# Attention scores on two halves of TensorE with float32r parts, three banks for maxima and four for scores

## The chip, the cores and the metric

The kernel runs on one core of a Trainium2 chip. The metric is the device time of one execution in microseconds (us), given as the median of three runs. The profile comes from one further execution with the hardware profiler on. PSUM, the memory that TensorE writes its products to, has eight banks of 512 float32 columns on 128 partitions; every tile called a bank below is one of them.

## What is computed

The input x is (2, 1024, 256). A block with attention stands between two expert layers of half weight:

```python
x = x + 0.5 * ffn(layernorm(x), Wg, w1, w2)
x = x + attention(layernorm(x), Wq, Wk, Wv, Wo)
x = x + 0.5 * ffn(layernorm(x), Wg, w1, w2)

def attention(x, Wq, Wk, Wv, Wo):          # 16 heads, 4 key heads, 16 columns each
    q, k = rope(heads(x @ Wq)), rope(heads(x @ Wk))
    v = heads(x @ Wv)
    k, v = repeat(k, 4), repeat(v, 4)
    scores = q @ k.T / sqrt(16)
    scores = scores + slopes[h] * minimum(pos_k - pos_q, 0)
    scores = where(pos_k > pos_q, -inf, scores)
    return merge(softmax(scores) @ v) @ Wo
```

The change touches the attention alone, so both expert layers stay as they are.

## The kernel before

The kernel is written in blocks that follow each other, with a barrier of all engines between two: the first expert layer, `project`, `attend`, `project_out`, the second expert layer. Within a block each engine has a program of its own, in the order in which it is written, and engines wait for each other by semaphores.

`project` works on four chunks of 512 tokens. TensorE multiplies with float32r operands (float32 rounded by the engine), each split into a high part and a rest, so that three products make one exact one. VectorE multiplies the results with the tables of the rotary encoding (`p_terms`, L1015), GpSimd adds them up (`p_rot`), and then each of q and k is split into three bfloat16 parts (`p_parts`): ScalarE casts, VectorE subtracts (L1021), ScalarE casts again, and the third part is a subtraction too, on GpSimd for q and on VectorE for k (`leave_second`, L803). SyncE's queue stores the parts to DRAM (L842), q first and then k for each chunk. After the second chunk, which ends the first batch, it issues the load of one group into `kt` and `qt` (`load_parts`, L1050 and L1053), and then the stores of the last two chunks.

The product of q and k is one bfloat16 matmul per tile: the parts are laid out below each other, six combinations of 16 rows make 96 rows, 2 more rows hold the shift of the softmax, and 6 the linear bias (constant rows, L827 and L828). A head's rows are thus 104 (`KROWS`).

`attend` works on eight groups, one for each batch and key head, with four query heads each. A group needs two passes over the scores. The first has queries on partitions: TensorE makes `a_mscore` (L1242, three banks), VectorE takes the maximum of each row (L1370). The second has keys on partitions and the negative maximum in the shift rows: TensorE makes `a_score` (L1258, two banks), ScalarE takes the exponential (L1355) into `a_probs`. TensorE then multiplies these with the values, the four heads in four quarters of its columns, so that one round of L1278 does four heads (`a_oT`, two banks). One bank, `a_misc`, is for transposes. Both passes go over the lower triangle in 12 pieces of 512, 384, 256 or 128 columns for each head, so there are 48 units for either pass. Eight of the 12 pieces end on the diagonal: there a second product of 128 columns, of the identity with a table of large negative numbers, adds the mask (L1246 and L1261).

The maxima of the next group run ahead between the exponents of this one. A planner (`found_by`, L1148) sets where: it gives each piece a cost by its columns and spreads the maxima by it; the order of their pieces is `MAX_ORDER`. A value round follows the four heads of the next piece. The engines' group loops are hardware loops. Before the first group the maxima of group 0 run alone, then its shifts are transposed, copied and sent into `qt` by two transfers (L1183).

Of the kernel before, what the change touches and what calls it, by code (L numbers as in the profile page):

```python
# [703 lines left out]
PARTS = 3  # L704
MEETS = [PARTS - s for s in range(PARTS)]
PROWS = sum(MEETS) * HD
SHIFT_ROWS, ALIBI_ROWS = 2, 6
KROWS = PROWS + SHIFT_ROWS + ALIBI_ROWS


def project(nc, X, x_dram, Wq, Wk, Wv, consts, held, q_dram, k_dram, qt, kt, v_all):
# [8 lines left out]
    with ExitStack() as ctx:  # L720
# [15 lines left out]
        identf, identb, future = held  # L736
# [16 lines left out]
        HALVES = (2, 1)  # L753
        terms = [sb(f"p_terms{i}", [P, 2 * n, CHUNK], F32) for i, n in enumerate(HALVES)]
        rot = [[sb(f"p_rot{i}{c}", [P, n, CHUNK], F32) for c in range(2)] for i, n in enumerate(HALVES)]
        parts = [[sb(f"p_parts{i}{c}", [P, PARTS, n, CHUNK], BF16) for c in range(2)]
# [24 lines left out]
        s_p0 = sem("p_part0")  # L781
        s_r1 = sem("p_rest1")
        s_p1 = sem("p_part1")

        s_p2 = [sem(f"p_part2{i}") for i in range(2)]
# [12 lines left out]
        scratch = (q_dram, k_dram)  # L798
        def leave_second(eng, c, i):

            m = rows[i]
            eng.wait_ge(s_p1, 2 * c + i + 1)
            eng.tensor_tensor(parts[i][c % 2][0:m, 2, :, :], rot[i][c % 2][0:m, :, :],  # L803
                              parts[i][c % 2][0:m, 1, :, :], ALU.subtract).then_inc(s_p2[i], 1)
# [4 lines left out]
        def _(sp):  # L809
# [6 lines left out]
            load_x(1)  # L816
            for w, cols, at in ((Wq, slice(0, NQ), 0), (Wk, slice(0, NK), NQ), (Wk, slice(0, KH), NQ + NK),
                                (Wv, slice(0, NK), V0)):
                sp.dma_start(wraw[:, :, at:at + cols.stop],
                             w.rearrange("(k p) n -> p k n", p=P)[:, :, cols]).then_inc(s_w, 16)  # L820
# [4 lines left out]
            sp.dma_start(identb[:, :], consts["identb"]).then_inc(s_load, 16)  # L825
            sp.dma_start(future[:, :], consts["future"]).then_inc(s_load, 16)
            sp.dma_start(kt[PROWS:KROWS, :, :], consts["key_rows"]).then_inc(s_load, 16)  # L827
            sp.dma_start(qt[PROWS:KROWS, :, :], consts["query_rows"]).then_inc(s_load, 16)  # L828
            for c in range(CHUNKS):
                b, t0 = c * CHUNK // SEQ, c * CHUNK % SEQ  # L830
                for i in range(2):
                    sp.wait_ge(s_p0, 2 * c + i + 1)
                    sp.wait_ge(s_p1, 2 * c + i + 1)
                    sp.wait_ge(s_p2[i], c + 1)
                    dst = scratch[i][b, :, :, :, :, t0:t0 + CHUNK]
                    if i == 0:
                        dst = dst.rearrange("m e j h t -> (j h) (m e) t")
                        src = parts[i][c % 2][:, :, :, :].rearrange("p m e t -> p (m e) t")
                    else:
                        dst = dst.rearrange("m e j h t -> (e j h) m t")  # L840
                        src = parts[i][c % 2][0:NK, :, 0, :]
                    sp.dma_start(dst, src).then_inc(s_store[i][c % 2], 16)  # L842
                if (c + 1) * CHUNK == SEQ:

                    for i in range(2):
                        for n in range(2):
                            sp.wait_ge(s_store[i][n], 16 * (c + 1) // 2)
                    load_parts(sp, q_dram, k_dram, qt, kt, 0, 1, s_load)
            for i in range(2):
                for n in range(2):  # L850
                    sp.wait_ge(s_store[i][n], 16 * CHUNKS // 2)
            sp.wait_ge(s_load, 16 * (4 + PARTS + sum(MEETS)))

        @block.gpsimd
        def _(pool):
            for c in range(CHUNKS):
                for i in range(2):
                    m = rows[i]
                    pool.wait_ge(s_terms, after(TERMS, c, i))
                    if c >= 2:  # L860

                        pool.wait_ge(s_p1, 2 * (c - 2) + i + 1)
                        pool.wait_ge(s_p2[i], c - 1)
# [3 lines left out]
                if c:  # L867
                    leave_second(pool, c - 1, 0)
            leave_second(pool, CHUNKS - 1, 0)
# [50 lines left out]
        def _(act):  # L920
            root(act, veps, sd, s_var, s_sd, 0)
# [13 lines left out]
            def part(c, i, n):  # L935
                m = rows[i]
                if n == 0:
                    act.wait_ge(s_rot, after(ROTS, c, i))
                    if c >= 2:

                        act.wait_ge(s_store[i][c % 2], 16 * (c // 2))
                else:
                    act.wait_ge(s_r1, 2 * c + i + 1)
                act.copy(parts[i][c % 2][0:m, n, :, :], rot[i][c % 2][0:m, :, :]).then_inc((s_p0, s_p1)[n], 1)
# [12 lines left out]
            for c in range(CHUNKS + 1):  # L957

                if c:
                    part(c - 1, 0, 0)  # L960
                if c + 1 < CHUNKS:
                    split_chunk(c + 1)
                if c:
                    part(c - 1, 0, 1)
                    part(c - 1, 1, 0)
# [3 lines left out]
                if c:  # L969
                    part(c - 1, 1, 1)  # L970
# [4 lines left out]
        def _(dve):  # L975
# [13 lines left out]
            normalise_group(0)  # L989
            dve.wait_ge(s_whi, 2)  # L990
# [13 lines left out]
            dve.wait_ge(s_const, 16)  # L1004

# [12 lines left out]
            def leave_first(c, i):  # L1018
                m = rows[i]
                dve.wait_ge(s_p0, 2 * c + i + 1)  # L1020
                dve.tensor_tensor(rot[i][c % 2][0:m, :, :], rot[i][c % 2][0:m, :, :], parts[i][c % 2][0:m, 0, :, :],  # L1021
                                  ALU.subtract).then_inc(s_r1, 1)

            for c in range(CHUNKS + 1):
                if c < CHUNKS:
                    terms_of(c, 0)
                if c:
                    leave_first(c - 1, 0)
# [4 lines left out]
                if c:  # L1033
                    leave_first(c - 1, 1)
                if c + 2 < CHUNKS:
                    normalise_group(c + 2)
                if c:
                    leave_second(dve, c - 1, 1)


def load_parts(sp, q_dram, k_dram, qt, kt, first, last, loaded):


    b = first // KV_HEADS
    groups = slice(first % KV_HEADS, (last - 1) % KV_HEADS + 1)
    heads = slice(groups.start * GROUP, groups.stop * GROUP)
    row = 0
    for part, meets in enumerate(MEETS):
        n = meets * HD
        sp.dma_start(kt[row:row + n, first:last, :],  # L1050
                     k_dram[b, 0:meets, :, :, groups].rearrange("m e j h t -> (m e j) h t")).then_inc(loaded, 16)
        for m in range(meets):
            sp.dma_start(qt[row + m * HD:row + (m + 1) * HD, first * GROUP:last * GROUP, :],  # L1053
                         q_dram[b, part, :, :, heads].rearrange("e j h t -> (e j) h t")).then_inc(loaded, 16)
        row += n
# [3 lines left out]

MAX_PIECES = [(i, c * BANK, min(BANK, (i + 1) * P - c * BANK))  # L1060
              for i in range(QT_TILES) for c in range(2) if (i + 1) * P > c * BANK]
EXP_PIECES = [(j, max(j * P, c * BANK), BANK * (c + 1) - max(j * P, c * BANK))
              for j in range(QT_TILES) for c in range(2) if BANK * (c + 1) > j * P]
PIECES = len(MAX_PIECES)

MAX_ORDER = (4, 5, 8, 1, 9, 11, 10, 0, 3, 6, 7, 2)

STEPS = GROUP * PIECES  # L1070

# [551 lines left out]
```

## Time and profile before

| | us |
|---|---|
| median of three runs | 1028.14 (1027.17 to 1028.6) |
| the profiled execution | 1030.52 |
| its span, first to last instruction | 1028.7 |
| first expert layer | 0 to 306.2 |
| `project` | 306.2 to 378.4 |
| `attend` up to the first exponent | 378.4 to 410.4 |
| `attend`, eight groups | 410.4 to 699.7 |
| `project_out` | 699.7 to 721.9 |
| second expert layer | 721.9 to 1028.7 |

Times in the rows are in us from the start of the span, and the profiled execution's own time is 1.8 longer than its span. PE is TensorE's matmuls, PEld its weight loads, DVE VectorE, ACT ScalarE, POOL GpSimd and SPq SyncE's queue of transfers. The durations of PE in the profile overlap, since matmuls are pipelined: the pace of TensorE is the distance of two starts. The groups of `attend` start at 410.4, 451.3, 488.6, 524.4, 560.1, 595.9, 631.6 and 665.1. The mean granted TensorE clock over the span was 0.93 of full speed.

### The profile page before, as it was taken

How to read it: one execution, taken by the hardware profiler on the slowest of the kernel's cores; microseconds unless marked ns; L12 is line 12 of the kernel's file. 1: busy time of each engine (PE TensorE's matmuls, PEld its weight loads, DVE VectorE, ACT ScalarE, POOL GpSimd, SP SyncE). 2: the span in 40 equal slices, each digit the busy share in tenths (PEclk: the TensorE clock that was granted, in tenths of full speed). 3: DMA queues.
4: the chain of work that ended last, by engine and by line, in shares of the span. 5: the costliest groups of instructions: out<-in, count | busy, mean ns of one | idle time of the engine just before them, and what ended most of it. 6: DMA issues, size and time to landing. Idle time of an engine off the chain costs nothing. (4 is left out here: it accounts for less than half of the span.)

```text
span 1028.7 us, 19429 instructions
## 1 busy us (share of the span) xinstructions
PE 882.4 (86%) x6412; PEld 692.5 (67%) x6412; DVE 579.7 (56%) x1378; ACT 493.4 (48%) x1111; POOL 237.6 (23%) x198
## 2 busy tenths in 40 slices
PE   6289999999956837979999999888729999999994
PEld 6289999999954612433444344327718999999994
DVE  6744445554406868757777777505675444455540
ACT  6144444555413420746756666663715444445540
POOL 0124433344331530000000000000021444333423
PEclk9999999999987956989999999998558999999997
DMA  9215544444227188930000000000731455454414
GB/s 319 99 42 134 129 122 121 115 92 101 49 38 200 52 182 109 117 95 2 0 1 1 0 1 1 1 1 1 239 110 52 111 133 127 122 120 115 91 21 108
DMA packets 60887, 89.35 MB, mean 87 GB/s; under 512 B 8593, under 2 KB 53393, under 8 KB 60241
## 3 DMA queue, kind: packets, MB, share of 16 engines
q1 hardware_dynamic: 45488, 67.87, 24.1%
q0 software_dynamic: 15360, 20.98, 12.3%
q8 instruction: 22, 0.36, 0.2%
q14 instruction: 17, 0.13, 0.0%
HBM read 67.34 MB, written 26.21 MB: 91 GB/s over the span
## 5 line engine op out<-in xcount | busy, mean ns | idle before, releaser
L1355 ACT ACTIVATE a_probs<-a_score 128x512 f32<-128x512 f32 (+3 forms) x384 | 173.9, 490 | 135.6 <-PE a_score L1261 103.6
L1370 DVE TENSOR_REDUCE a_piecemax<-a_mscore 128x1 f32<-128x512 f32 (+3 forms) x384 | 193.4, 551 | 64.3 <-PE a_mscore L1246 32.9
L1242 PE MATMUL a_mscore<-kt,qt 104*128 (+3 forms) x384 | 128.7, 353 | 22.9 <-SPq L1187 16.9
L1258 PE MATMUL a_score<-qt,kt 104*128 (+3 forms) x384 | 127.5, 338 | 17.8 <-ACT a_probs L1355 7.3
L1258 PEld LDWEIGHTS a_score<-qt,kt 104*128 (+1 forms) x384 | 37.1, 97 | 109.3 <-ACT a_probs L1355 54.5
L668 DVE SCALAR_TENSOR_TENSOR hlo_a<-up_a,hhi_a 128x320 fp32r<-128x320 f32 x128 | 62.9, 491 | 75.8 <-ACT hhi_a L510 72.8
L668 DVE SCALAR_TENSOR_TENSOR hlo_b<-up_b,hhi_b 128x320 fp32r<-128x320 f32 x128 | 62.9, 491 | 75.7 <-ACT hhi_b L510 72.7
L322 POOL DMA_INDIRECT accumulated<-ysb_b,row_out_b x40 | 62.8, 1569 | 129.6 <-ACT ysb_b L518 105.0
L322 POOL DMA_INDIRECT accumulated<-ysb_a,row_out_a x40 | 62.6, 1566 | 129.8 <-ACT ysb_a L518 105.4
L433 PE MATMUL down_a<-w2hi_a,hhi_a 128*128 128x256 f32 x320 | 92.2, 288 | 0.0
L433 PE MATMUL down_b<-w2hi_b,hhi_b 128*128 128x256 f32 x320 | 92.2, 288 | 0.0
L433 PE MATMUL down_b<-w2hi_b,hlo_b 128*128 128x256 f32 x320 | 90.5, 283 | 0.0
L433 PE MATMUL down_a<-w2lo_a,hhi_a 128*128 128x256 f32 x320 | 90.5, 283 | 0.0
L433 PE MATMUL down_a<-w2hi_a,hlo_a 128*128 128x256 f32 x320 | 90.5, 283 | 0.0
L433 PE MATMUL down_b<-w2lo_b,hhi_b 128*128 128x256 f32 x320 | 90.5, 283 | 0.0
L1278 PE MATMUL a_oT<-a_probs,a_vg 128*32 128x512 f32 (+3 forms) x768 | 82.7, 504 | 0.0
L414 PE MATMUL up_a<-xthi_a,w1hi_a 128*128 128x320 f32 x256 | 80.3, 314 | 0.9 <-DVE xtlo_a L660 0.9
L414 PE MATMUL up_b<-xthi_b,w1hi_b 128*128 128x320 f32 x256 | 80.3, 314 | 0.9 <-DVE xtlo_b L660 0.9
L414 PE MATMUL up_a<-xtlo_a,w1hi_a 128*128 128x320 f32 x256 | 80.1, 313 | 0.0
L414 PE MATMUL up_a<-xthi_a,w1lo_a 128*128 128x320 f32 x256 | 80.0, 313 | 0.0
L414 PE MATMUL up_b<-xtlo_b,w1hi_b 128*128 128x320 f32 x256 | 80.0, 313 | 0.0
L414 PE MATMUL up_b<-xthi_b,w1lo_b 128*128 128x320 f32 x256 | 79.9, 312 | 0.0
(266 smaller groups left out, 1975.7 us busy)
## 6 DMA issues: line engine op xcount, KB each, us to landing
w1raw_a<-in_L_ffn_w SPq DMA_DIRECT2D x8, 1024.0 KB, 6.2
w2raw_a<-in_L_ffn_w SPq DMA_DIRECT2D x8, 1024.0 KB, 5.3
w1raw_b<-in_L_ffn_w SPq DMA_DIRECT2D x8, 1024.0 KB, 6.2
w2raw_b<-in_L_ffn_w SPq DMA_DIRECT2D x8, 1024.0 KB, 5.3
q_parts<-p_parts SPq DMA_DIRECT2D x4, 768.0 KB, 4.1
qt<-q_parts SPq DMA_DIRECT2D x6, 512.0 KB, 21.4
qt<-q_parts SPq DMA_DIRECT2D x6, 384.0 KB, 15.3
X<-in_L_attn_x SPq DMA_DIRECT2D x4, 512.0 KB, 6.5
```

Source lines behind the costliest of these rows:

```text
L322: pool.indirect_dma_start(out=acc[:, :], out_offset=bass.IndirectOffsetOnAxis(ap=row_out[:, e * ROWTILES + r:e * ROWTILES + r + 1], axis=0 ...
L414: mm = pe.matmul(o, w[:, k, f * P:(f + 1) * P], x[:, a:a + HALFCAP], start=(n == 0), stop=(n == 3 * KD - 1))
L433: mm = pe.matmul(o, h[:, f, r * P:(r + 1) * P], w[:, f, :], start=(n == 0), stop=(n == 3 * KF - 1))
L668: dve.scalar_tensor_tensor(hlo[:, f, a:a + HALFCAP], up[i % 4][:, 0:HALFCAP], 0.0, hhi[:, f, a:a + HALFCAP].bitcast(F32), ALU.max, ALU.sub ...
L1242: mm = pe.matmul(mscore[m % NM][:, 0:w], qt[:, n * GROUP + hh, i * P:(i + 1) * P], kt[:, n, k0:k0 + w], start=True, stop=True)
L1258: mm = pe.matmul(score[s % NS][:, 0:w], kt[:, n, j * P:(j + 1) * P], qt[:, n * GROUP + hh, q0:q0 + w], start=True, stop=True)
L1278: mm = pe.matmul(oT[2 * HD * hh:2 * HD * (hh + 1), q0:q0 + w], vg[:, j, :], probs[t % 2][hh][:, 0:w], start=(j == 0), stop=(j == (BANK * ( ...
L1355: act.activation(probs[t % 2][hh][:, 0:w], score[s % NS][:, 0:w], ACT.Exp).then_inc(expd, 1)
L1370: dve.tensor_reduce(piecemax[:, hh, t:t + 1], mscore[m % NM][:, 0:MAX_PIECES[t][2]], AX.X, ALU.max, negate=True).then_inc(reduced, 1)
```

## The change

q and k are split into two parts of float32r instead of three of bfloat16. Three combinations of 16 rows make 48, with 2 rows for the linear bias and 2 for the shift 52. That is less than half of TensorE's 128 rows, so the even heads lie in rows 0 to 51 and the odd ones in 64 to 115 (`LANES`), and a product names one half. Maxima use 50 of the rows. The third parts, `leave_second` and the second casts are gone.

In `attend` the eight banks are now three for maxima (`a_ring`, which the transposes of shifts and outputs use as well, in a fixed order of uses), four for scores and one for `a_oT`; `a_probs` has four buffers instead of two. Where a piece has 256 columns or fewer, two heads of one half share a bank, one ScalarE or VectorE instruction and, for scores, one product: 40 units for each pass. The mask is two products of 64 columns in the unit's own half (`hide_future`), out of a table `masks` that takes the place of `identb` and `future`. The planner is replaced by a fixed order: in each round r an even-half score unit, two maximum units of the next group (odd, then even) and an odd-half score unit; rounds 0 to 3 and 8 to 11 carry masks for both kinds, and rounds 4 to 7 for neither. Value rounds follow by hand, with none in rounds 3 and 11 and two in rounds 0 and 4. All groups are unrolled. `vg` has two buffers.

The constant rows come by one load into the `p_terms` buffers (`fixed`), are rounded on ScalarE and VectorE and placed by six transfers into `qt` and `kt`; VectorE waits for these (`s_placed`) before it writes `p_terms`. `load_group` loads one group by eight transfers (1.2 MB). Group 0 is issued after the second chunk's stores, group 1 after the third's, group 2 after the last's, group 3 at the start of `attend`, and group n+4 after the shifts of group n.

```diff
-PARTS = 3
-MEETS = [PARTS - s for s in range(PARTS)]
-PROWS = sum(MEETS) * HD
-SHIFT_ROWS, ALIBI_ROWS = 2, 6
+PARTS = 2
+PROWS = 3 * HD
+ALIBI_ROWS, SHIFT_ROWS = 2, 2
+MROWS = PROWS + ALIBI_ROWS
+KROWS = MROWS + SHIFT_ROWS
+LANES = (0, 64)
...
-            sp.dma_start(kt[PROWS:KROWS, :, :], consts["key_rows"]).then_inc(s_load, 16)
-            sp.dma_start(qt[PROWS:KROWS, :, :], consts["query_rows"]).then_inc(s_load, 16)
+            sp.wait_ge(s_rounded, 2)
+            for par, lane in enumerate(LANES):
+                rows = slice(par * 2 * PAIRS, (par + 1) * 2 * PAIRS)
+                for row, src in ((PROWS, fixed_hi), (PROWS + 1, fixed_lo)):
+                    sp.dma_start(qt[lane + row:lane + row + 1, :, :].bitcast(F32),
+                                 src[rows].bitcast(F32)).then_inc(s_placed, 16)
+                sp.dma_start(kt[lane + PROWS:lane + KROWS, :, :].bitcast(F32),
+                             fixed_hi[FIXED // 2:FIXED].bitcast(F32)).then_inc(s_placed, 16)
...
-                    load_parts(sp, q_dram, k_dram, qt, kt, 0, 1, s_load)
+                    load_group(sp, q_dram, k_dram, qt, kt, 0, loaded)
+                elif (c + 1) * CHUNK > SEQ:
+                    load_group(sp, q_dram, k_dram, qt, kt, c - 1, loaded)
...
             dve.wait_ge(s_const, 16)
+            dve.wait_ge(s_placed, 16 * 3 * PARITY)
...
-    NM, NS = 3, 2
+    RING, SCORES, NPROBS = 3, 4, 4
...
+            def hide_future(bank, at, w, kind, p, lane, done):
+                for half in range(2):
+                    cols = at + half * P // 2
...
+                    mm = pe.matmul(out, masks[lane:lane + P // 2, table:table + P],
+                                   ident if p is not None else ident.rearrange("p (h x) -> p h x", h=2),
+                                   start=False, stop=True, skip_group_check=True)
+                mm.then_inc(done, 1)
...
+            def exp_unit(n, r, x, par):
...
+                if k >= SCORES:
+                    pe.wait_ge(expd, k - SCORES + 1)
+                keys = kt[lane:lane + KROWS, n, j * P:(j + 1) * P]
...
+                    for x in range(EACH[r]):
+
+                        exp_unit(n, r, x, 0)
+                        if m < GROUPS:
+                            max_unit(m, r, x, 1)
+                            max_unit(m, r, x, 0)
+                        exp_unit(n, r, x, 1)
...
+                    if r == 0 and n:
+                        v_round(n - 1, NR - 2)
+                        v_round(n - 1, NR - 1)
+                    elif r == 4:
+                        v_round(n, 2)
+                        v_round(n, 3)
+                    elif r not in (0, 3, NR - 1):
+                        v_round(n, r - 1)
```

TensorE in a group of `attend`, a masked stretch and the first unmasked scores behind it, before. A row is line, operation, output and inputs, and the output's size:

```order
L1258 MATMUL a_score<-qt,kt 128x384
L1261 MATMUL a_score<-a_identb,a_future 128x128
L1242 MATMUL a_mscore<-kt,qt 128x512
L1246 MATMUL a_mscore<-a_future,a_identb 128x128
L1258 MATMUL a_score<-qt,kt 128x384
L1261 MATMUL a_score<-a_identb,a_future 128x128
L1278 MATMUL a_oT<-a_probs,a_vg 32x512 x4
L1258 MATMUL a_score<-qt,kt 128x512
L1242 MATMUL a_mscore<-kt,qt 128x512
L1246 MATMUL a_mscore<-a_future,a_identb 128x128
```

And now, a masked round (each product with its two masks), with the unmasked round 4 in the next piece:

```order
L1252 MATMUL a_score<-qt,kt 128x384
L1221 MATMUL a_score<-a_masks 128x64 x2
L1233 MATMUL a_ring<-kt,qt 128x384
L1221 MATMUL a_ring<-a_masks 128x64 x2
L1233 MATMUL a_ring<-kt,qt 128x384
L1221 MATMUL a_ring<-a_masks 128x64 x2
L1252 MATMUL a_score<-qt,kt 128x384
L1221 MATMUL a_score<-a_masks 128x64 x2
```

```order
L1252 MATMUL a_score<-qt,kt 128x512
L1233 MATMUL a_ring<-kt,qt 128x512 x2
L1252 MATMUL a_score<-qt,kt 128x512 x2
L1233 MATMUL a_ring<-kt,qt 128x512 x2
L1252 MATMUL a_score<-qt,kt 128x512
L1268 MATMUL a_oT<-a_probs,a_vg 32x256 x4
L1268 MATMUL a_oT<-a_probs,a_vg 32x128 x4
```

What was one mask behind a full-height product is now two short ones in a half, and the masks of both kinds stand in the same rounds; the unmasked rounds hold nothing but products and two value rounds.

SyncE's queue in the last part of `project`, before, from the stores of the second chunk on:

```order
L842 DMA q_parts<-p_parts 128x6x512
L842 DMA k_parts<-p_parts 64x3x512
L1050 DMA kt<-k_parts 48x1024
L1053 DMA qt<-q_parts 16x4096 x3
L1050 DMA kt<-k_parts 32x1024
L1053 DMA qt<-q_parts 16x4096 x2
L1050 DMA kt<-k_parts 16x1024
L1053 DMA qt<-q_parts 16x4096
L842 DMA q_parts<-p_parts 128x6x512
L842 DMA k_parts<-p_parts 64x3x512
```

And now, from the second half of the load of group 0 on (each load is twice the four rows that begin at L1048):

```order
L1048 DMA kt<-k_parts 32x1024
L1050 DMA kt<-k_parts 16x1024
L1052 DMA qt<-q_parts 32x1x2048
L1055 DMA qt<-q_parts 16x2048
L842 DMA q_parts<-p_parts 128x2x512
L842 DMA q_parts<-p_rot 128x2x512
L846 DMA k_parts<-p_parts 16x4x512
L846 DMA k_parts<-p_rot 16x4x512
L1048 DMA kt<-k_parts 32x1024
```

The stores of the third chunk, which stood behind one load and in front of the last stores, now have a second load behind them, and the last chunk's stores stand behind that.

## Rows read from the trace of the kernel before

**Rows 1.** Stages: window, us; busy us (instructions) of PE, PEld, DVE, ACT, POOL; clock, DMA, GB/s:

```profile
378.40:410.40 32.00, 25.09 (x97) 8.42 (x98) 27.78 (x63) 1.28 (x1) 0.83 (x4) 0.61 0.91 118
410.40:451.30 40.90, 33.85 (x255) 14.45 (x253) 25.85 (x56) 22.81 (x49) 0.24 (x1) 0.92 0.87 135
524.40:560.10 35.70, 34.15 (x266) 14.52 (x266) 26.31 (x57) 22.74 (x50) 0.47 (x2) 1.00 0.00 0
665.10:699.70 34.60, 27.19 (x194) 8.46 (x192) 2.03 (x6) 22.27 (x51) 0.24 (x1) 0.95 0.00 1
363.00:371.00 8.00, 0.00 (x0) 0.00 (x0) 5.80 (x4) 3.76 (x10) 5.23 (x4) 0.50 0.89 137
```

**Rows 2.** Groups by shape, 524.4 to 560.1, VectorE: busy us, mean ns | idle before:

```profile
L1370 DVE TENSOR_REDUCE a_piecemax<-a_mscore 128x1 f32<-128x512 f32 x24 | 15.6, 686 | 3.7 <-PE a_mscore L1242 3.0 <-PE a_mscore L1246 0.5
L1370 DVE TENSOR_REDUCE a_piecemax<-a_mscore 128x1 f32<-128x384 f32 x8 | 4.1, 555 | 2.2 <-PE a_mscore L1246 2.2
L1370 DVE TENSOR_REDUCE a_piecemax<-a_mscore 128x1 f32<-128x256 f32 x8 | 3.1, 417 | 0.6 <-PE a_mscore L1246 0.6
L1370 DVE TENSOR_REDUCE a_piecemax<-a_mscore 128x1 f32<-128x128 f32 x8 | 1.9, 282 | 1.4 <-PE a_mscore L1246 1.4
```

**Rows 3.** Single instructions of TensorE, 579 to 583.3: start us, duration us:

```profile
579.15 0.22 PE L1261 MATMUL a_score<-a_identb,a_future 128*128 128x128 bf16 x1
579.30 1.07 PE L1278 MATMUL a_oT<-a_probs,a_vg 128*32 128x512 f32 x8
580.30 0.39 PE L1258 MATMUL a_score<-qt,kt 104*128 x1
...
580.96 0.38 PE L1242 MATMUL a_mscore<-kt,qt 104*128 x1
581.46 0.39 PE L1258 MATMUL a_score<-qt,kt 104*128 x1
...
583.02 0.22 PE L1261 MATMUL a_score<-a_identb,a_future 128*128 128x128 bf16 x1
583.08 0.27 PE L1242 MATMUL a_mscore<-kt,qt 104*128 x1
```

**Rows 4.** Single instructions of TensorE, float32r products elsewhere:

```profile
327.38 0.39 PE L904 MATMUL p_half<-p_xtlo,p_whi 128*64 128x512 f32 x1
327.62 0.39 PE L904 MATMUL p_half<-p_xthi,p_wlo 128*64 128x512 f32 x1
...
327.98 0.28 PE L914 MATMUL p_v<-p_whi,p_xtlo 128*128 128x64 f32 x1
328.09 0.28 PE L914 MATMUL p_v<-p_whi,p_xthi 128*128 128x64 f32 x1
...
783.61 0.39 PE L414 MATMUL up_b<-xthi_b,w1hi_b 128*128 128x320 f32 x1
783.84 0.31 PE L414 MATMUL up_b<-xtlo_b,w1hi_b 128*128 128x320 f32 x1
783.99 0.31 PE L414 MATMUL up_b<-xthi_b,w1lo_b 128*128 128x320 f32 x1
```

**Rows 5.** Single issues of SyncE's queue, 362 to 376:

```profile
362.83 0.33 SPq L1050 DMA_DIRECT2D kt<-k_parts  x1
...
375.21 0.59 SPq L842 DMA_DIRECT2D k_parts<-p_parts  x1
```

**Rows 6.** Single instructions of VectorE in the projection:

```profile
323.39 2.48 DVE L1015 TENSOR_TENSOR p_terms<-p_half,p_tables 128x512 f32<-128x512 f32 x4 [1.42 <-PE p_half L904]
...
355.48 3.12 DVE L803 TENSOR_TENSOR p_parts<-p_rot,p_parts 64x512 bf16<-64x512 f32 x1 [0.69 <-ACT p_parts L944]
365.71 3.07 DVE L803 TENSOR_TENSOR p_parts<-p_rot,p_parts 64x512 bf16<-64x512 f32 x1 [0.68 <-ACT p_parts L944]
```

**Rows 7.** All DMA traffic from 321 to 336:

```profile
DMA packets 163, 0.67 MB, mean 45 GB/s; under 512 B 122, under 2 KB 148, under 8 KB 148
```

More of the change, by code:

```diff
@@ L735, in project @@
         NW = V0 + NK
-        identf, identb, future = held
+        identf, masks = held
         tables = sb("p_tables", [P, 4, SEQ], F32)
@@ L796, in after @@
             return c * sum(counts) + sum(counts[:i + 1])
[L798 to L804, printed above, removed]
+        fixed = terms[0][0:FIXED, 0:2, :]
+        fixed_hi = terms[0][0:FIXED, 2:4, :].bitcast(F32R)
+        fixed_lo = terms[1][0:PARITY * 2 * PAIRS, :, :].bitcast(F32R)
         block = ctx.enter_context(nc.Block())
@@ L829, in _ @@
             for c in range(CHUNKS):
                 b, t0 = c * CHUNK // SEQ, c * CHUNK % SEQ
[L831 to L842, printed above, removed]
+                for m, (made, buffers) in enumerate(((s_hi_part, parts), (s_lo_part, rot))):
+                    sp.wait_ge(made[0], c + 1)
+                    sp.dma_start(q_dram[b, m, :, :, :, t0:t0 + CHUNK].rearrange("e j h t -> (j h) e t"),
+                                 buffers[0][c % 2][:, :, :].bitcast(F32)).then_inc(s_store[0][c % 2], 16)
@@ L843, in _ @@
+                for m, (made, buffers) in enumerate(((s_hi_part, parts), (s_lo_part, rot))):
+                    sp.wait_ge(made[1], c + 1)
+                    sp.dma_start(k_dram[b, :, :, m, :, t0:t0 + CHUNK].rearrange("e j h t -> (e j) h t"),
+                                 buffers[1][c % 2][0:NK, 0, :].bitcast(F32)).then_inc(s_store[1][c % 2], 16)
                 if (c + 1) * CHUNK == SEQ:
@@ L1033, in _ @@
                 if c:
-                    leave_first(c - 1, 1)
+                    lo_part(c - 1, 1)
                 if c + 2 < CHUNKS:
                     normalise_group(c + 2)
[L1037 to L1055, printed above, removed]
@@ new lines, with maxima_of, ring_uses, maxima @@
+UPTO = [sum(EACH[:r]) for r in range(NR + 1)]
+UNITS = UPTO[NR]
+AHEAD = NR - 5
+MAX_ORDER = list(range(AHEAD, NR)) + list(range(AHEAD))
+TURN_LOW, TURN_HIGH, TURN_SHIFTS = 6, 2, 8
+def maxima_of(n, r):
+    return n + (2 if r >= AHEAD else 1)
+def ring_uses():
+    uses = []
+    def maxima(m, r):
+        if m < GROUPS:
+            uses.extend(("max", m, r, x, par) for x in range(EACH[r]) for par in (1, 0))
+    for r in MAX_ORDER:
+        maxima(0, r)
+    uses.append(("shifts", 0))
+    for r in range(AHEAD, NR):
+        maxima(1, r)
+    for n in range(GROUPS):
+        for r in range(NR):
+            maxima(maxima_of(n, r), r)
+            if r == TURN_HIGH and n:
+                uses.append(("out", n - 1, 1))
+            if r == TURN_LOW:
+                uses.append(("out", n, 0))
+            if r == TURN_SHIFTS and n + 1 < GROUPS:
+                uses.append(("shifts", n + 1))
+    uses.append(("out", GROUPS - 1, 1))
+    return {u: k for k, u in enumerate(uses)}
@@ new lines, in turn_out, with maxima @@
+            def turn_out(n, c):
+                use = USE["out", n, c]
+                pe.wait_ge(emptied, use - RING + 1)
+                pe.wait_ge(osb_ok, 2 * n + c + 1)
+                for i in range(BANK // P):
+                    mm = pe.transpose(ring[use % RING][:, i * P:(i + 1) * P], osb[:, c, i * P:(i + 1) * P],
+                                      identf[:, :])
+                mm.then_inc(turned, 1)
+            def maxima(m, r):
+                for x in range(EACH[r]):
+                    for par in (1, 0):
+                        max_unit(m, r, x, par)
```

582 lines of the change are left out of this document (277 added, 305 removed).

## The prediction, made before the changed kernel was run

> **What bounds the kernel now.** I read the stages first, then the costliest groups by shape in one steady stretch of attention, then single instructions there, then the queues ahead of it. The change touches the projection, attention and nothing of the two expert layers, so only 306.2 to 699.7 us counts.
>
> Attention's eight groups fill 410.4 to 699.7, 289.3 us. A steady group takes 35.7 us, in which TensorE is busy 34.2, VectorE 26.3 and ScalarE 22.7, at full clock [rows 1]. TensorE is the bound, but its busy figure overlaps. Its pace shows in starts: three products of 512 columns from 580.30 to 580.96 are 0.22 us each, a mask 0.06 (583.02 to 583.08), a 512-column value round 1.00 (579.30 to 580.30) plus 0.09 on entry (0.15 from 579.15 instead of 0.06) [rows 3]. A group has 36,864 score columns: 15.8 us. It has 64 masks: 3.8. Its value rounds, with 0.2 fixed and the rest by columns, are 6 x 1.09 + 2 x 0.86 + 2 x 0.65 + 2 x 0.42 = 10.4. With some 1.3 of transposes (an estimate: nine products and their entries) that is 31.3. The other 4.4 are waits of the kind between 580.96 and 581.46: 0.50 where a product needs 0.22 [rows 3]. There the next score has no bank, because ScalarE still holds both.
>
> **Score banks, part by part.** Four banks instead of two take that wait away: a unit now waits for the fourth one before it. I count all 4.4 us as gone and say below what is late next.
>
> **Masked rounds.** Eight of a group's twelve rounds carry masks, and now both kinds of products are masked in the same rounds. A unit there is one product and then two masks of 64 columns in the same half of TensorE, and the next unit, in the other half, stands behind the second mask. So the halves hardly overlap in these rounds. A float32r product of 512 columns takes 0.23 (327.38 to 327.62), and float32r weights set a pace of 0.11 where the product is short (327.98 to 328.09) [rows 4]. Where bf16 products of 120 columns are followed by float32r, the first takes 0.23 (783.61 to 783.84) instead of 0.15: 0.08 of weights lies bare [rows 4]. A 512-column unit is then between 0.23 + 2 x 0.03 = 0.29 (half of the 0.06 for half the columns, weights hidden) and 0.23 + 0.06 + 0.11 = 0.40 (second mask's weights and the next product's both bare). No row shows two halves, so I take the middle, 0.35. Per group: 16 units of 512 at 0.35, 16 of 384 at 0.29, 4 exponent units of two 256s in one product at 0.35, 4 maximum units of two 256 products at 0.41, and for 128 columns 4 at 0.23 and 4 at 0.39: 5.6 + 4.6 + 1.4 + 1.6 + 0.9 + 1.6 = 15.7. Before, products and masks of the same eight rounds were 15.8 + 3.8 less the 32 unmasked products at 0.22: 12.6. They get dearer by 3.1.
>
> The Trainium skill, "TensorE: Matmul & The Clock Gate", Part 3, The mechanism, says that weight loads overlap running matmuls where the row group differs, while matmuls issue strictly in order. By the first half a unit would be 0.29 and a group 2.9 us shorter; the second half is the reason why the order of masks costs anything. No run here shows either in two halves.
>
> **Unmasked rounds.** Four rounds of 8 products, halves taking turns: at 0.23 in pairs, 0.93 a round, 3.7 instead of 7.0. This saves 3.3.
>
> **Rest of TensorE.** Value rounds lose two entries and exits (10.0), transposes stay 1.3. TensorE's sum is 15.7 + 3.7 + 10.0 + 1.3 = 30.7.
>
> **What is late next.** In the four unmasked rounds VectorE is: sixteen reductions at 0.65 (15.6 over 24 [rows 2]) are 10.4. A group's VectorE time beyond reductions is 26.3 [rows 1] less 24.7 (the four rows of [rows 2]), 1.6, and nearly all of it falls into these rounds now. TensorE has 3.7 + 4.2 + 0.5 = 8.4 there. It waits 12.0 - 8.4 = 3.6, less the two banks that VectorE can still be behind (1.3): 2.3. A group is 30.7 + 2.3 = 33.0. The third ring bank is shared with the transposes, which is inside these figures. Eight fewer fixed parts each on VectorE and ScalarE lie beside TensorE and are worth nothing except in the last group.
>
> **The groups' sum.** First group 35 (the clock was 0.92 there and it is 40.9 now [rows 1]), five at 33, the seventh 29 (five rounds without maxima), the last 26.5: ScalarE's 22.3 busy [rows 1] and 4.2 for start and end, since with four banks it need not wait for TensorE in 34.6. The sum is 35 + 165 + 29 + 26.5 = 255.5 against 289.3: -33.8. At 0.29 a unit it is -55, at 0.40 -15.
>
> **Projection.** Two things work against each other, and a queue decides.
>
> First, the constant rows. Before, 0.64 MB of them went to sixteen neighbouring partitions of two tensors, taking the whole window 321 to 336 at 45 GB/s, with little traffic beside it [rows 7], and nobody waited. Now 0.5 MB goes to rows 48 to 51 of each half, out of buffers that the first products (p_terms) overwrite, so VectorE waits for the landing. Behind the tables and the inputs (321, and 1.5 more for two new loads) 0.5 MB at 45 GB/s is 11.6 us, landing at 336 instead of a start at 323.4 [rows 6]: +12.6. The bounds are +7 (both halves side by side without gaps) and +19 (one after the other). The Trainium skill, "SBUF — State Buffer", Door 1: The DMA port swizzle, gives four neighbouring partitions one port of 27 GB/s. By that 256 KB for each of two ports is an estimate of 9.7 us side by side or 19.4 in turn, which would put the landing at 334 to 344. The rate of 45 GB/s over two such groups agrees.
>
> Second, two parts instead of three. The third part's subtractions held VectorE 3.1 us at 355.48 and at 365.71 [rows 6], about 3 ahead of chunk 2, and the last chunk's second cast and subtraction some 4.5: together -13.7. The last part is ready near 374 as before (375.2 [rows 5]).
>
> Third, SP's queue. Before, one group's load stood ahead of the last stores (issued from 362.83, stores to 375.21 [rows 5]). Now chunk 1 is stored 5.4 later (+12.6, less the 3 ahead of chunk 2 and the 3.1 at 355.48, less part of a cast), and two groups' loads of 1.2 MB stand ahead of the last stores, which the barrier waits for. At the 137 GB/s of 363 to 371 [rows 1] a load is 8.6; I take 6, since half of its rows are spread over 32 partitions instead of 16, and 3.7 for a chunk's stores. Load from 369 to 375, stores to 378.6, load to 384.6, stores to 388, landing at 390: attention's barrier falls 11 after 378.4 [rows 1]. Bounds are +4 and +16. Maxima of the first group then run as before, VectorE's 24 us, with their loads already there; the shifts now pass float32r and two transfers: +1.
>
> **Sum against the profiled execution.** -33.8 + 11 + 1 = -21.8: a span of 1028.7 - 21.8 = 1006.9. The profiled execution took 1030.5, 2.4 above the median of 1028.1, so the median forecast is 1028.1 - 21.8 = 1006.
>
> **Rivals.** *Faster: weights load ahead into the other half.* A masked unit is 0.29, groups are 30, and with the projection at +4 it comes to 1028 - 55 + 4 = 977. For it: the four column quarters of the value product do start together in this kernel (a round of eight in 1.07 us busy [rows 3]). Against: at 783.61 a load did lie bare.
>
> *Slower: the halves take turns and each float32r load lies bare.* A unit above 0.41 turns the balance, since each 0.01 is 48 x 8 units, 3.6 us in all, and the forecast has 21.8 to lose. At 0.43 and with unmasked products one by one at 0.23 (no pairs: +3.7 a group, of which VectorE hides 3.6) a group is 37: 1028 - 1 + 12 = 1039. For it: [rows 4] at 783.61, and masks that pin a half. Against: one load would have to bare more than 0.11.
>
> *Slower by the clock.* In the maxima alone before 410.4 the granted clock averaged 0.61 of full with TensorE busy 25.1 of 32.0, and in the last group, 27.2 of 34.6 busy, 0.95 [rows 1]. Half-filled products could fall to 1.2 GHz. Then a unit is above 0.5 and the time is over 1060. I give it little, as TensorE waits less than in the last group.
>
> *No gain in attention because the waits of 4.4 were not the banks.* Then groups stay near 35.7 and the queue of the projection shows: 1030 to 1035. I count it with the slower ones.
>
> **How the numbers follow.** Forecast (985 to 1026) 0.55; faster rival 0.17; slower ones 0.22, of them the clock 0.04; 0.06 remain for 1026 to 1030, within the 0.2% that a measurement can tell. Faster 0.72, same 0.06, slower 0.22. The range 976 to 1038 leaves out about 2 in 10 at its ends.
>
> **What would show it.** In the profile after: steady groups of 33 us; starts of masked 512 units 0.35 apart; unmasked products in pairs within 0.25; VectorE back to back in those four rounds; the first p_terms near 336 with a DMA named ahead of it; attention's first reduction near 390. Wrong would be groups over 36, a granted clock under 0.9 in them, or a projection that ends before 380.

## The result, and the profile after

The changed kernel takes 979.55 us (median of 4, 978.95 to 982.59) where the kernel before took 1028.37 on the same chip: a ratio of 0.953, 95% interval 0.951 to 0.955. The forecast was 1006 with a range of 976 to 1038. The direction held and the time lies just inside the range, but the gain is 48.8 us where 22 were forecast, so more than half of it was not forecast.

The profiled execution has a span of 980.5 (1028.7 before). Its stages, in the columns of [rows 1], with the projection first, the maxima alone, the first group, a steady group and the last two together:

```profile
305.50:393.60 88.10, 43.30 (x224) 33.96 (x224) 43.17 (x103) 24.57 (x56) 19.16 (x12) 0.73 0.58 158
393.60:429.10 35.50, 32.86 (x149) 20.47 (x149) 32.57 (x62) 1.28 (x1) 1.17 (x4) 0.50 0.42 84
429.10:459.40 30.30, 29.36 (x271) 14.63 (x271) 24.54 (x47) 20.55 (x42) 0.00 (x0) 0.87 0.08 22
516.60:545.20 28.60, 27.61 (x291) 13.84 (x289) 24.63 (x50) 20.32 (x44) 0.29 (x1) 1.00 0.23 56
602.40:652.90 50.50, 47.23 (x451) 21.68 (x449) 17.93 (x39) 40.15 (x86) 0.29 (x1) 1.00 0.01 2
```

A steady group takes 28.6 instead of 35.7 [rows 1] at the same clock, and VectorE's 24.6 are now nearer to it than before. The whole difference by stage, read from the ends of the stages of both traces:

| stage | before | after | measured | forecast |
|---|---|---|---|---|
| end of the projection | 378.4 | 393.6 | +15.2 | +11 |
| attention up to the first exponent | 32.0 | 35.5 | +3.5 | +1 |
| eight groups | 289.3 | 223.8 | -65.5 | -33.8 |
| output projection | 22.2 | 20.8 | -1.4 | 0 |
| second expert layer | 306.8 | 306.8 | 0 | 0 |
| sum | 1028.7 | 980.5 | -48.2 | -21.8 |

Single instructions of TensorE, with starts as in [rows 3], in a masked round of 512 columns and further on in one of 384:

```profile
516.37 0.50 PE L1233 MATMUL a_ring<-kt,qt 50*128 50x512 f32 x1
516.38 0.50 PE L1252 MATMUL a_score<-qt,kt 52*128 52x512 f32 x1
516.71 0.20 PE L1221 MATMUL a_ring<-a_masks 64*128 64x64 bf16 x1
516.72 0.20 PE L1221 MATMUL a_score<-a_masks 64*128 64x64 bf16 x1
516.75 0.19 PE L1221 MATMUL a_ring<-a_masks 64*128 64x64 bf16 x1
516.76 0.19 PE L1221 MATMUL a_score<-a_masks 64*128 64x64 bf16 x1
516.78 0.48 PE L1252 MATMUL a_score<-qt,kt 52*128 52x512 f32 x1
516.79 0.48 PE L1233 MATMUL a_ring<-kt,qt 50*128 50x512 f32 x1
...
539.40 0.44 PE L1252 MATMUL a_score<-qt,kt 52*128 52x384 f32 x1
...
541.07 1.07 PE L1268 MATMUL a_oT<-a_probs,a_vg 128*32 128x512 f32 x8
```

This is where the gain is. The two products start 0.01 apart, their four masks follow together, and the next pair starts 0.40 after the first (516.38 to 516.78). In the program each unit is a product and its two masks, one unit behind the other, so one of these two products has started ahead of the two masks that stand before it. By these starts each half works off its own units, side by side with the other. A round of eight 384-column units takes 1.67 (539.40 to 541.07), a wait included; the forecast had 8 x 0.29 = 2.3.

The Trainium skill, "TensorE: Matmul & The Clock Gate", Part 3, The mechanism, says that matmuls keep the program's order in start and end. The starts at 516.37 to 516.72 do not agree with that across the two halves, and the measurement decides.

VectorE, groups by shape in the same steady group (columns as [rows 2]): the idle time ahead of the 512-column reductions has gone from 3.7 [rows 2] to 0.7.

```profile
L1377 DVE TENSOR_REDUCE a_piecemax<-a_ring 128x1 f32<-128x512 f32 x25 | 15.6, 683 | 0.7 <-PE a_ring L1221 0.4 <-PE a_ring L1233 0.3
```

The projection and what follows it, from the timelines of VectorE and of SyncE's queue, and from that queue's waits (us, times, longest):

```profile
337.85 2.48 DVE L1017 TENSOR_TENSOR p_terms<-p_half,p_tables 128x512 f32<-128x512 f32 x4 [10.99 <-DMA kt<-p_terms]
...
419.81 6.81 DVE L1377 TENSOR_REDUCE a_piecemax<-a_ring 128x1 f32<-128x512 f32 x12 [0.44 <-PE a_ring L1233]
426.74 2.14 DVE L1373 TENSOR_REDUCE a_piecemax<-a_ring 128x2 f32<-128x512 f32 x4
```

```profile
378.26 0.67 SPq L1048 DMA_DIRECT2D kt<-k_parts  x1
...
385.06 0.77 SPq L846 DMA_DIRECT2D k_parts<-p_rot  x1
385.87 0.59 SPq L1048 DMA_DIRECT2D kt<-k_parts  x1
...
389.77 0.58 SPq L1055 DMA_DIRECT2D qt<-q_parts  x1
```

```profile
SPq L858 <- DMA k_parts<-p_rot: 2.7, 1, 2.7
```

VectorE's first `p_terms` stands at 337.85 behind 11 us of waiting for the placed constant rows; it was 323.39 [rows 6]. The last stores are issued until 385.8 behind the load of group 1, the load of group 2 is issued behind them until 390.4, and SyncE then waits another 2.7 for the stores. Ahead of the first exponent VectorE does 16 reductions for group 1 (9.0 us from 419.81).

This execution's projection is the longest of six that have it unchanged. In the runs below with one half, with units in runs, without masks, with two score banks and with four banks for maxima it ends between 388.7 and 391.5, and the first `p_terms` stands between 334.6 and 337.5.

### The profile page after: what moved, and what is told of

Same layout as the page of the kernel before. It is cut to its first block and busy times, and to the rows that moved or that the text cites. A ratio compares the mean times of both kernels' runs of the same rounds, so it can differ in the third digit from the quotient of the medians.

```text
span 980.5 us, 18082 instructions
## 1 busy us (share of the span) xinstructions
PE 841.7 (86%) x6604; PEld 701.8 (72%) x6604; DVE 561.0 (57%) x1304; ACT 469.2 (48%) x1040; POOL 227.9 (23%) x186
## 5 line engine op out<-in xcount | busy, mean ns | idle before, releaser
L1233 PE MATMUL a_ring<-kt,qt 50*128 50x512 f32 (+3 forms) x384 | 141.4, 462 | 24.9 <-PEq L725 18.2
L1351 ACT ACTIVATE a_probs<-a_score 128x512 f32<-128x512 f32 (+1 forms) x256 | 126.8, 584 | 63.4 <-PE a_score L1221 48.0
L1377 DVE TENSOR_REDUCE a_piecemax<-a_ring 128x1 f32<-128x512 f32 (+1 forms) x256 | 150.4, 650 | 10.1 <-PE a_ring L1221 6.8
L1233 PEld LDWEIGHTS a_ring<-kt,qt 50*128 50x128 f32 x384 | 72.0, 208 | 49.2 <-DVE a_piecemax L1377 22.6
L1252 PE MATMUL a_score<-qt,kt 52*128 52x512 f32 (+1 forms) x256 | 99.0, 464 | 0.2 <-ACT a_probs L1348 0.2
L1268 PE MATMUL a_oT<-a_probs,a_vg 128*32 128x512 f32 (+3 forms) x768 | 79.6, 501 | 0.2 <-ACT a_probs L1348 0.2
```

The lines of the kernel that those rows point to most:

```text
L1233: mm = pe.matmul(bank[:, at * w:(at + 1) * w], qt[lane:lane + MROWS, 2 * m + q, i * P:(i + 1) * P], kt[lane:lane + MROWS, m, k0:k0 + w], s ...
L1252: mm = pe.matmul(bank[:, 0:w], keys, qt[lane:lane + KROWS, 2 * n + p, q0:q0 + w], start=True, stop=True, skip_group_check=True)
L1268: mm = pe.matmul(oT[2 * HD * hh:2 * HD * (hh + 1), q0 - c * BANK:q0 - c * BANK + w], vg[:, n % 2, j, :], probs[r % NPROBS][:, hh, 0:w], st ...
L1351: act.activation(to[:, p, par, :], score[k % SCORES][:, 0:w], ACT.Exp).then_inc(expd, 1)
L1377: dve.tensor_reduce(piecemax[:, par, p, i:i + 1, k0 // BANK], ring[use % RING][:, 0:w], AX.X, ALU.max, negate=True).then_inc(emptied, 1)
```

## The experiments

Ratios are against runs of the kernel before on the same chip, with 95% intervals.

### One half for all scores

```diff
-                p, lane, use = EXP_UNITS[r][x], LANES[par], USE["max", m, r, x, par]
+                p, lane, use = EXP_UNITS[r][x], LANES[0], USE["max", m, r, x, par]
...
-                p, lane, k = EXP_UNITS[r][x], LANES[par], PARITY * (exp_count(n, r, x) - 1) + par
+                p, lane, k = EXP_UNITS[r][x], LANES[0], PARITY * (exp_count(n, r, x) - 1) + par
```

> The units of the odd heads read the rows of the even half, masks too, so that all products of the scores use one half of TensorE (the odd heads' scores are then those of the even heads). Theory A, the halves work side by side: a 512-column unit with its masks takes 0.40 in its half, and two of them in both halves 0.40 too (starts 516.38 and 516.78). In one half the masked units add up, 9.3 to 18.6 us a group, and the unmasked ones from 3.8 to 7.4: steady groups of 37 to 38, the whole 1035 to 1050. Theory B, only the weights of the other half are hidden and products go in turn: a unit costs the bare weights of some 0.1 more, 48 units, groups of 33, the whole about 1015. Theory C, the gain is due to the banks and the joined units: groups stay at 28.6, the whole 980 to 985.

Measured: 1227.84, ratio 1.196 (1.192 to 1.199). Stages of it, a whole group, a stretch in which the clock had risen and most of the last group, and single instructions of TensorE in the second stretch:

```profile
556.60:624.20 67.60, 67.60 (x290) 36.60 (x289) 26.93 (x48) 22.93 (x42) 0.29 (x1) 0.50 0.09 19
533.00:539.80 6.80, 6.80 (x49) 3.68 (x49) 4.83 (x8) 4.19 (x8) 0.00 (x0) 1.00 0.02 4
871.00:895.60 24.60, 24.60 (x197) 11.50 (x196) 1.36 (x4) 19.75 (x43) 0.00 (x0) 1.00 0.01 1
```

```profile
536.60 0.48 PE L1233 MATMUL a_ring<-kt,qt 50*128 50x512 f32 x1
536.92 0.23 PE L1221 MATMUL a_ring<-a_masks 64*128 64x64 bf16 x2
536.99 0.47 PE L1233 MATMUL a_ring<-kt,qt 50*128 50x512 f32 x1
537.31 0.23 PE L1221 MATMUL a_ring<-a_masks 64*128 64x64 bf16 x2
537.38 0.48 PE L1252 MATMUL a_score<-qt,kt 52*128 52x512 f32 x1
```

At full clock a unit alone in its half has a pace of 0.39 (536.60, 536.99, 537.38), and in the changed kernel a pair in two halves has 0.40: the second half's unit adds 0.01. That is theory A's size, and it rules out C; B would need 0.58 for the pair (two units of 0.29). No theory had the time right. The granted clock was 0.50 in the maxima alone, as in the changed kernel, and here it hardly rose behind them: it averaged 0.53 from 429 to 871, with TensorE busy throughout. It did rise for the last group, which uses one half too. A steady group in one half at full clock can only be estimated: 33.8, half of the 67.6, if TensorE alone sets its pace. That is 5.2 above the 28.6 of two halves, less than the 37 to 38 of theory A.

### Units of one half in runs

```diff
-                    for x in range(EACH[r]):
-
-                        exp_unit(n, r, x, 0)
-                        if m < GROUPS:
-                            max_unit(m, r, x, 1)
-                            max_unit(m, r, x, 0)
-                        exp_unit(n, r, x, 1)
+                    for par in (1, 0):
+                        for x in range(EACH[r]):
+                            exp_unit(n, r, x, par)
+                            if m < GROUPS:
+                                max_unit(m, r, x, par)
...
```

> All units of a round for the odd half first, then all for the even half, on TensorE, VectorE and ScalarE alike, so that a unit's neighbour in the program is mostly of the same half. If each half of TensorE takes its instructions from a queue of its own that reaches past a run of units, a pair of masked units stays near 0.40 and groups at 28.6 to 29.5: 980 to 988. If only neighbours overlap and TensorE starts its instructions otherwise in the order of the program, the masked rounds cost nearly double, 9.3 to some 16, and groups come to 34 to 36: 1020 to 1040.

Measured: 1039.32, ratio 1.012 (1.009 to 1.015). Stages, TensorE in a round of 384 columns around the change from the odd to the even half, and ScalarE and VectorE ahead of it:

```profile
500.80:534.30 33.50, 32.90 (x290) 17.72 (x289) 25.27 (x49) 21.16 (x43) 0.29 (x1) 1.00 0.18 37
607.60:654.80 47.20, 46.82 (x290) 24.24 (x289) 26.17 (x49) 21.97 (x43) 0.29 (x1) 0.65 0.01 2
```

```profile
504.13 0.42 PE L1236 MATMUL a_ring<-kt,qt 50*128 50x384 f32 x1
504.40 0.23 PE L1224 MATMUL a_ring<-a_masks 64*128 64x64 bf16 x2
504.47 0.42 PE L1255 MATMUL a_score<-qt,kt 52*128 52x384 f32 x1
504.73 0.23 PE L1224 MATMUL a_score<-a_masks 64*128 64x64 bf16 x2
504.78 0.44 PE L1255 MATMUL a_score<-qt,kt 52*128 52x384 f32 x1
504.80 0.42 PE L1236 MATMUL a_ring<-kt,qt 50*128 50x384 f32 x1
```

```profile
501.15 2.67 DVE L1378 TENSOR_REDUCE a_piecemax<-a_ring 128x1 f32<-128x512 f32 x4
502.70 0.60 ACT L1352 ACTIVATE a_probs<-a_score 128x512 f32<-128x512 f32 x1
```

Within a run the units have the pace of one half, 0.34 (504.13, 504.47). Only where the half changes does a pair start together (504.78 and 504.80). The first even score did not start at 504.47 beside the odd one, two units ahead of it, although ScalarE had emptied all score banks of the round before by 503.3, and VectorE all its maxima by 503.8. So the overlap reached the neighbour in the program and not past it. At full clock a group is 33.5, close to the second expectation (34 to 36), 4.9 more than with halves taking turns. So of the 7.1 that a steady group won over the kernel before (35.7 to 28.6), 4.9 hang on the halves taking turns. The rest of the loss is mostly the clock: the group at 607.6 does the same work at 0.65 and takes 47.2.

### No masks

```diff
-                if k0 + w == (i + 1) * P:
+                if False:
...
-                if q0 == j * P:
+                if False:
```

> The masks are left out, so keys ahead of the query are not hidden. In a pair of units the masks and their weights are 0.17 to 0.20 of 0.40, with 24 pairs some 4.5 us of TensorE a group. If TensorE sets the pace of the masked rounds, groups fall from 28.6 until VectorE (24.6 busy) is late everywhere: 25.5 to 26.5, the whole 957 to 965. If VectorE or ScalarE set it, groups stay at 28 to 28.6: 975 to 980.

Measured: 971.64, ratio 0.946 (0.940 to 0.952), span 966.8; a steady group:

```profile
508.30:535.40 27.10, 25.26 (x195) 11.45 (x196) 24.63 (x49) 20.03 (x44) 0.29 (x1) 1.00 0.29 58
```

Between the two expectations: the masks are worth 1.5 of a steady group and not 4.5, and VectorE's 24.6 of 27.1 are then the nearest limit. TensorE's own waits for it are 1.2 here, where the changed kernel has 0.6. TensorE and VectorE are nearly balanced in the changed kernel.

### Two score banks

```diff
-    RING, SCORES, NPROBS = 3, 4, 4
+    RING, SCORES, NPROBS = 3, 2, 4
```

> Two score banks in place of four, all else as in the changed kernel. If a score that finds no free bank holds TensorE as before the change, which the prediction put at 4.4 us a group, groups come to 33: 1010 to 1020, or more, since a pair takes TensorE 0.40 now and ScalarE needs 0.52 for its unit. If two banks were enough, 980 to 984.

Measured: 1035.44, ratio 1.008 (1.005 to 1.011). The first two steady groups:

```profile
459.20:491.20 32.00, 28.34 (x291) 14.52 (x289) 25.36 (x49) 21.16 (x43) 0.29 (x1) 1.00 0.19 40
491.20:525.30 34.10, 30.86 (x291) 15.39 (x289) 25.33 (x48) 21.22 (x42) 0.29 (x1) 0.90 0.18 37
```

Two score banks fewer cost 3.4 a steady group at full clock (32.0 for 28.6), somewhat less than the 4.4 that the forecast put down to the wait for a score bank. The other steady groups take 34.2 to 34.4, with a granted clock that falls below full in each of them. The last group takes 45.3 at 0.62 (25.2 at 1.00 in the changed kernel), more than a third of the whole loss, and the time is past the 1010 to 1020 that was expected. With two score banks the whole gains nothing over the kernel before.

### The projection's two waits

The constant rows in buffers of their own, and `p_terms` no longer waiting:

```diff
-        fixed_hi = terms[0][0:FIXED, 2:4, :].bitcast(F32R)
-        fixed_lo = terms[1][0:PARITY * 2 * PAIRS, :, :].bitcast(F32R)
+        own = sb("p_fixed", [FIXED, 2, 2, CHUNK], F32)
+        fixed_hi = own[:, 0, :, :].bitcast(F32R)
+        fixed_lo = own[0:PARITY * 2 * PAIRS, 1, :, :].bitcast(F32R)
...
+            sp.wait_ge(s_placed, 16 * 3 * PARITY)
...
-            dve.wait_ge(s_placed, 16 * 3 * PARITY)
```

> The rounded constant rows get 8 KB a partition of their own, so VectorE's first p_terms no longer waits for their placing; SyncE waits for it at the end of the projection instead. Theory: the wait of 11.0 us ahead of 337.85 is on the path, since the chunks follow each other on VectorE, so the last parts are ready near 368 instead of 379 and the barrier falls 9 to 11 earlier: 968 to 971. Rival: the stores and loads in SyncE's queue and the placing itself share the transfers' rate and end only 3 to 5 earlier: 974 to 977.

The loads of groups 1 and 2 at the start of the attention:

```diff
-                elif (c + 1) * CHUNK > SEQ:
-                    load_group(sp, q_dram, k_dram, qt, kt, c - 1, loaded)
...
-            load_group(sp, q_dram, k_dram, qt, kt, KV_HEADS - 1, loaded)
+            for n in range(1, KV_HEADS):
+                load_group(sp, q_dram, k_dram, qt, kt, n, loaded)
```

> The loads of groups 1 and 2 are issued at the start of the attention instead of ahead of and behind the last stores. Theory: the last chunk's stores go at 379 instead of 383, no load's issue stands behind them (8 issues took 4.5 us, until 390.4), and the barrier falls 7 to 9 earlier: 970 to 973. The maxima of group 0 need none of the moved loads. Rival: the stores land late because the load of group 0 is still being moved, and the barrier gains 3 or less: 976 to 979.

> Rows of their own and the stores first together. If the two waits stand one behind the other, their gains add up to 16 to 20: 960 to 964. If the transfers' rate is behind both, no more than the larger of the two: 968 to 971.

Measured: 972.32, 973.13 and 964.12; ratios 0.945 (0.943 to 0.948), 0.947 (0.944 to 0.951) and 0.939 (0.936 to 0.942). The projection as one stage, of own rows, of stores first, and of both:

```profile
306.00:382.80 76.80, 40.38 (x224) 31.82 (x224) 42.84 (x103) 24.47 (x56) 19.26 (x12) 0.74 0.67 181
```

```profile
305.00:384.20 79.20, 43.52 (x224) 34.16 (x224) 43.00 (x103) 24.59 (x56) 19.17 (x12) 0.74 0.52 153
```

```profile
304.80:374.80 70.00, 39.93 (x224) 31.50 (x224) 42.84 (x103) 24.47 (x56) 19.28 (x12) 0.79 0.59 173
```

From 88.1 the stage falls by 11.3, by 8.9, and by 18.1 with both. But 88.1 is the longest of six; the other five are 83.6 to 85.9, and from these it falls by 7 to 9, 4 to 7 and 13 to 16. The times agree with that: they fall by 7.2 and 6.4, a little past the far ends of what was expected, and by 15.4 with both. So the waits stand one behind the other, and their gains add up.

### Four banks for maxima, three for scores

```diff
-    RING, SCORES, NPROBS = 3, 4, 4
+    RING, SCORES, NPROBS = 4, 3, 4
```

> Four banks for maxima and three for scores, all else as in the changed kernel. Steady groups have waits of TensorE for VectorE in the unmasked rounds (0.23 at 528.25 and 0.35 at 530.99) and for either in the fourth pair of the masked ones (0.2). Theory: the score banks are the scarcer ones, since two fewer cost 5.4 a group; one fewer costs 1 to 2, less 0.5 from the ring: groups of 29 to 30, the whole 983 to 991. Rival: VectorE is the later engine, the fourth ring bank takes its waits away and scores don't miss theirs: groups of 27.5 to 28, the whole 971 to 976.

Measured: 979.91, ratio 0.952 (0.947 to 0.958): no difference from the changed kernel that could be measured. A steady group, and the last two together:

```profile
512.70:540.20 27.50, 27.16 (x291) 14.55 (x289) 24.46 (x50) 20.13 (x43) 0.29 (x1) 1.00 0.23 56
595.10:652.90 57.80, 51.38 (x452) 23.34 (x450) 17.86 (x39) 40.63 (x87) 0.29 (x1) 0.97 0.01 2
```

Neither theory: the steady groups win 1.1 each, as the rival had it, and the maxima alone 2.3 (33.2 for 35.5). The last two, where scores alone come to set the pace, lose 7.3 (57.8 for 50.5), and the first group takes 33.7 at a clock of 0.70, for 30.3 at 0.87. The sum is level, this execution's shorter projection included. So each split of the banks is right for one phase.

### Banks by phase

The projection of both edits, four and three banks as long as there are maxima, and from round 7 of the seventh group on six for scores and one for the outputs' transposes:

```diff
+        def score_bank(k):
+            if k < LAST_UNIT:
+                return score[k % SCORES]
+            return (DONE + FREED)[(k - LAST_UNIT) % MORE][1]
...
-                bank = score[k % SCORES]
+                bank = score_bank(k)
...
```

> The projection of e7_both, four banks for maxima and three for scores as in e8_ring4, but from round 7 of the seventh group on, where no maxima are left, the scores use six banks and the outputs' transposes one. Theory: e8_ring4 won 1.1 us in each steady group (27.5 for 28.6) and lost it where scores alone set the pace (27.6 for 22.0 in the last group, 26.9 for 25.3 in the seventh) and in the first group (33.7 for 30.3). With the end's banks given to the scores, the last two groups take 24.5 and 21.5 to 22, and only the first group's 3 stay: 958 to 962 beside 964 of e7_both. Rival: the loss in the last group was not the banks, and it stays at 26 or more: 964 to 970.

Measured: 953.17, ratio 0.928 (0.925 to 0.931), the fastest kernel here. A steady group, and the last two together:

```profile
521.10:548.60 27.50, 27.18 (x291) 14.51 (x289) 24.46 (x49) 20.12 (x43) 0.29 (x1) 1.00 0.17 56
576.10:624.20 48.10, 43.74 (x451) 19.78 (x449) 17.81 (x38) 39.75 (x85) 0.29 (x1) 1.00 0.01 2
```

The steady groups keep their 27.5, and the end is 48.1 where it was 50.5 with four score banks and 57.8 with three. It is better than expected for two reasons: the first group did not lose its 3 (29.8 us at a clock of 0.85, where the run with these banks throughout had 33.7 at 0.70), and the maxima alone are shorter with the fourth bank (33.3, for 35.5 in the run with both edits).

### The kernel before, with banks the other way

```diff
-    NM, NS = 3, 2
+    NM, NS = 2, 3
```

> The kernel before with three banks for scores and two for maxima instead of two and three. The prediction put 4.4 us of a steady group's 35.8 down to scores that find no bank. If that is so, one more bank takes a good part of it away and the last group, which has scores alone, falls from 32.1 to 27 or less; the steady groups fall to 33 to 34.5 unless the maxima now miss their third bank: 1008 to 1020. Rival: maxima miss theirs as much, groups stay at 35 to 37 and only the last two gain: 1018 to 1032.

Measured: 1036.45, ratio 1.009 (1.007 to 1.011). A steady group and the last, and two waits from 530 to 566:

```profile
531.10:568.30 37.20, 34.78 (x266) 14.25 (x265) 26.79 (x57) 22.66 (x51) 0.47 (x2) 1.00 0.00 0
676.70:706.10 29.40, 24.27 (x194) 8.41 (x192) 2.02 (x6) 21.13 (x51) 0.24 (x1) 1.00 0.00 1
```

```profile
PEld a_mscore L1242 <- DVE a_piecemax L1370: 2.2, 6, 0.7
PE a_mscore L1242 <- DVE a_piecemax L1370: 1.1, 4, 0.3
```

The last group, scores alone, falls from 34.6 [rows 1] to 29.4: there the wait was mostly the score banks. The clock was 0.95 before and 1.00 here, which is worth 1.7 of the 5.2 at most (an estimate: 0.05 of 34.6). The steady groups get slower, 37.2 for 35.7: the maxima miss their third bank, and the two waits for VectorE above are not among the waits of the kernel before from 524.4 to 560.1. That is the rival, a little worse than it said. It does not show how much of the 4.4 in a steady group of the kernel before was score banks alone.

## Why the forecast missed, step by step

- **Masked rounds: the step that failed.** The forecast said that "the halves hardly overlap in these rounds" since the next unit "stands behind the second mask", and took 0.35 a unit, 15.7 a group. Measured is 0.40 for a pair, 0.20 a unit. From a round's first product to what follows it, the eight masked rounds of a steady group take 1.90 + 2.00 + 2 x 1.67 + 1.03 + 1.02 + 2 x 0.68 = 10.7, waits included. This is 5.0 less in a steady group, more than the 4.4 by which the forecast of such a group was too long. Both ends of its range (0.29 and 0.40 a unit) were built on products in turn, so neither held 0.20; the faster rival at 0.29 had the same fault.
- **Score banks.** Right in kind: two fewer cost 3.4 a group at full clock in the changed kernel against 4.4 forecast, and a third one takes 5.2 from the last group of the kernel before, part of it clock. That all of 4.4 was theirs in the steady groups stays unshown.
- **Unmasked rounds and VectorE.** Forecast 3.7 and a wait of 2.3, 6.0; measured from the first product to what follows 1.77 + 1.75 + 1.92 + 1.97 = 7.4. VectorE is late there as forecast, and the run with a fourth maximum bank shows it (27.5 for 28.6). The term was 1.4 short.
- **Value rounds and transposes.** 10.0 and 1.3 forecast, 9.1 and 1.4 measured: small. The group is 10.7 + 7.4 + 9.1 + 1.4 = 28.6 where 33.0 stood.
- **First and last groups.** 30.3 for 35, 25.3 for 29, and the last from its first exponent to the end of the stage 25.2 for 26.5.
- **Constant rows.** +12.6 forecast, 14.5 measured (323.39 to 337.85; 334.6 to 337.5 in the five other runs). The size is right, its working is not. The terms 321, 1.5 and 11.6 come to 334.1 and not to 336. The 45 GB/s was taken for the rate of the whole window, but the trace of the kernel before books 108 GB/s from 321 to 327 and 3 from 327 to 336, and in the changed kernel all traffic from 324 to 337 is 28. So the agreement with 45 that the prediction saw is none, and the near hit is in part luck. The Trainium skill, "SBUF — State Buffer", Door 1: The DMA port swizzle, led to an estimated landing at 334 to 344; 337.85 lies in it, without telling the two transfers side by side from those in turn.
- **SyncE's queue.** The loads of groups 0 and 1 stood ahead of the last stores as forecast (load from 369.3 where 369 stood, the last stores issued by 385.8 where 388 stood). The stores landed at 393 for 390, 7 after their issue, where the two runs without the loads around them had 3.5 and 4.0. The load of group 2 behind them was left out of the forecast; no run moves it alone, so its share stays open. The forecast end of 389.4 lies within the 388.7 to 393.6 of the six executions, so the +15.2 is at the long end of a step that was about right.
- **Maxima alone.** "Run as before" missed that 16 reductions of group 1 (9.0) now come before the first exponent, where it was 9 (4.3): +3.5 for +1. The granted clock was 0.50 there, for 0.61 before, and no run separates the two.
- **The clock rival.** It did not come in the steady groups of the changed kernel (1.00). It came in three other runs: with one half (0.53 from 429 to 871), in a group with units in runs (0.65), and in groups with two score banks (0.90), where the halves do take turns. What sets it stays open.

That the time lies inside the range is luck. The groups' -65.5 is outside the -55 to -15 that the prediction gave them, and in the profiled execution (982.59) the projection and the maxima alone took 6.7 more than forecast: with +11 and +1 it would have stood at 975.9, past the range's edge.

## What to carry to other kernels

Before pricing small products on parts of TensorE, ask how the parts stand to each other in the program: here halves that took turns unit by unit ran side by side, and halves in runs mostly did not. Bound an overlap that no row shows from full overlap up, not from the middle of two serial cases. Once TensorE is cheaper, look for the banks' owner phase by phase; a split that is level in the sum can still be right in each phase.

## What was not expected of the hardware

- A product of one half started ahead of two masks of the other half that stand before it in the program, and a pair of masked units in two halves (0.40) cost what one costs alone (0.39).
- The overlap went to the next unit and no further: in runs of four the group was 33.5 at full clock.
- A busy engine did not hold the clock by being busy. With all scores in one half, TensorE was busy for the whole group (67.6 of 67.6) at a granted clock of 0.50, the lower level of 1.2 GHz, while the last group, in one half too, had 1.00. With the halves in runs a group came at 1.00 and one at 0.65. With the halves in turn all steady groups of the changed kernel were at 1.00, but its maxima alone were at 0.50 with TensorE busy 32.9 of 35.5. So it is not shown that working in one half is what costs the clock.
